# Inverse row sums turned by VectorE and laid out through DRAM, and three banks in turn for turned halves, in an attention kernel on one core

## The edit

VectorE puts the inverses into the first 8 of 32 columns (the rest is cleared once by GpSimd), and turns the 128x32 tile in 32x32 blocks. SyncE stores the four blocks to DRAM and, once they are there, reads each head's row of 256 back onto 32 partitions as `divisor`. GpSimd's spread, TensorE's two transposes and ScalarE's copy are gone. The value sums have one bank instead of two (TensorE's first value product of a chunk waits until the chunk before is divided, and the division moves from tile 4 to tile 2 of a chunk), and the turned halves take three banks in turn instead of two fixed ones. GpSimd makes the biases of layer 0 in a loop of its own. The constants of the guarded variant that follows `attend` stay as they were.

```diff
@@ -36,11 +36,13 @@
 TILES = CHUNKS * HG * QT
 CT = HG * QT
 INVERT_AT = 3
-DIVIDE_AT = 4
+DIVIDE_AT = 2
 TRAIL = 3
 SCALAR_COPIES = (0, 2, 4)
 FIRST_BIAS = 2
 AHEAD = 3
+T_BANKS = 3
+V_BATCH = 2
 LATE = 2
 FLAGS = TILES
 SLOTS = GROUPS * CHUNKS + LATE
@@ -59,6 +61,7 @@
         self.k = nc.dram_tensor("k_parts", [GROUPS, 2, P, N], F32).ap()
         self.v = nc.dram_tensor("v_rows", [GROUPS, P, NT * P], F32).ap()
         self.o = nc.dram_tensor("attended_t", [SLOTS, P, CHUNK], F32).ap()
+        self.inverses = nc.dram_tensor("inverse_sums", [GROUPS * CHUNKS, HG * QT, P], F32).ap()
         self.flags = nc.dram_tensor("maybe_zero_rows", [P, TILES], F32).ap()
         self.x1 = nc.dram_tensor("x_between", [B, N, D], F32).ap()
 
@@ -408,14 +411,14 @@
         else:
             maybe_zero = m.sb("maybe_zero", [P, TILES])
         probs = m.sb("probs", [P, 2, HG, NT, CHUNK])
-        row_sums = m.sb("row_sums", [P, 2, QT, HG])
-        inverse = m.sb("inverse", [P, 2, QT, HG])
+        row_sums = m.sb("row_sums", [P, 2, HG, QT])
+        inverse = m.sb("inverse", [P, 2, HD])
+        inverse_t = m.sb("inverse_t", [P, 2, HD])
         divisor = m.sb("divisor", [P, 2, CHUNK])
-        inverse_wide = m.sb("inverse_wide", [P, 2, QT, HG, HD])
         out_t = m.sb("out_t", [P, 2, CHUNK])
         s_ps = m.ps("s_ps", [P, 2, N])
-        t_ps = m.ps("t_ps", [P, 2, HALF])
-        o_ps = m.ps("o_ps", [P, 2, HALF])
+        t_ps = m.ps("t_ps", [P, T_BANKS, HALF])
+        o_ps = m.ps("o_ps", [P, HALF])
 
         ident_loaded = m.sem("ident_loaded")
         qk_loaded = [m.sem(f"qk_loaded{j}") for j in range(HG)]
@@ -430,8 +433,10 @@
         high_copied = m.sem("high_copied")
         pv_done = m.sem("pv_done")
         inverted = m.sem("inverted")
-        spread = m.sem("spread")
-        taken = m.sem("taken")
+        inverse_turned = m.sem("inverse_turned")
+        inverse_stored = m.sem("inverse_stored")
+        divisor_loaded = m.sem("divisor_loaded")
+        cleared = m.sem("cleared")
         out_ready = m.sem("out_ready")
         out_stored = [m.sem(f"out_stored{i}") for i in range(2)]
         if layer == 0:
@@ -448,6 +453,7 @@
         QK_IN = 16 * 8
         LAST = GROUPS * TILES
         LAST_CHUNK = GROUPS * CHUNKS
+        BLOCKS = P // HD
 
 
         scalar_high = [sum(t % CT in SCALAR_COPIES for t in range(n)) for n in range(CT + 1)]
@@ -468,7 +474,7 @@
             t = n % TILES
             keys = slice(half * NT // 2, (half + 1) * NT // 2)
             return engine_copy(probs[:, t // CT % 2, t // QT % HG, keys, t % QT * P:(t % QT + 1) * P],
-                               t_ps[:, half].rearrange("p (k n) -> p k n", k=NT // 2))
+                               t_ps[:, (2 * n + half) % T_BANKS].rearrange("p (k n) -> p k n", k=NT // 2))
 
         block = ctx.enter_context(nc.Block())
 
@@ -490,6 +496,18 @@
             def store(d):
                 sp.wait_ge(out_ready, d + 1)
                 sp.dma_start(scratch.o[d + LATE], out_t[:, d % 2]).then_inc(out_stored[d % 2], 16)
+            def store_inverse(d):
+                sp.wait_ge(inverse_turned, d + 1)
+                for a in range(BLOCKS):
+                    sp.dma_start(scratch.inverses[d, :, a * HD:(a + 1) * HD], inverse_t[a * HD:a * HD + HG * QT, d % 2]).then_inc(inverse_stored, 16)
+            def load_divisor(d):
+                sp.wait_ge(inverse_stored, 16 * BLOCKS * (d + 1))
+                for j in range(HG):
+                    sp.dma_start(divisor[j * HD:(j + 1) * HD, d % 2].rearrange("p (u n) -> p u n", u=QT),
+                                 scratch.inverses[d, j * QT:(j + 1) * QT].partition_broadcast(HD)).then_inc(divisor_loaded, 16)
 
             load_qk(0, 0)
             load_adj(0, 0)
@@ -507,11 +525,15 @@
                 r, c = cc // CHUNKS, cc % CHUNKS
                 b = r // KD
                 for j in range(HG):
-                    if j == HG // 2 and cc >= 2:
-                        store(cc - 2)
                     if c == CHUNKS - 1 and r + 1 < GROUPS:
                         sp.wait_ge(scored, r * TILES + c * CT + (j + 1) * QT)
                         load_qk(r + 1, j)
+                    if j == 0 and cc >= 2:
+                        store(cc - 2)
+                    if j == 1 and cc:
+                        store_inverse(cc - 1)
+                    if j == 2 and cc:
+                        load_divisor(cc - 1)
                 if c == 0 and r % KD == 1 and b < B - 1:
                     sp.wait_ge(negated, r * TILES)
                     for q in range(NT):
@@ -519,8 +541,10 @@
                 if c == 1 and 1 <= r < GROUPS - 1:
                     sp.wait_ge(pv_done, r * CHUNKS)
                     load_v(r + 1)
-            for d in range(LAST_CHUNK - 2, LAST_CHUNK):
-                store(d)
+            store(LAST_CHUNK - 2)
+            store_inverse(LAST_CHUNK - 1)
+            load_divisor(LAST_CHUNK - 1)
+            store(LAST_CHUNK - 1)
             for i in range(2):
                 sp.wait_ge(out_stored[i], 16 * (LAST_CHUNK // 2))
             if layer == 1:
@@ -530,12 +554,6 @@
 
         @block.gpsimd
         def _(pool):
-            def spread_inverse(d):
-                pool.wait_ge(inverted, d + 1)
-                if d >= 2:
-                    pool.wait_ge(pv_done, d - 1)
-                nc.gpsimd.tensor_copy(inverse_wide[:, d % 2], inverse[:, d % 2].unsqueeze(3).broadcast_to([P, QT, HG, HD])).then_inc(spread, 1)
             def make_bias(b, q):
 
                 k = b * NT + q - FIRST_BIAS
@@ -552,20 +570,17 @@
 
             for sem in spent:
                 pool.sem_clear(sem)
+            nc.gpsimd.memset(inverse[:], 0.0).then_inc(cleared, 1)
             if layer == 0:
                 pool.wait_ge(beta_loaded, 16)
                 pool.wait_ge(first_ready, FIRST_BIAS)
-            for cc in range(LAST_CHUNK + 1):
-                r, c = cc // CHUNKS, cc % CHUNKS
-                b, turn = cc // (KD * CHUNKS), cc % (KD * CHUNKS)
-                if layer == 0 and b < B:
-                    if cc < CHUNKS - 1:
-                        for u in range(QT):
-                            make_bias(0, (cc + 1) * QT + u)
-                    elif b + 1 < B and turn >= CHUNKS and turn < CHUNKS + NT:
-                        make_bias(b + 1, turn - CHUNKS)
-                if cc:
-                    spread_inverse(cc - 1)
+                for q in range(FIRST_BIAS, NT):
+                    make_bias(0, q)
+                for b in range(1, B):
+                    for q in range(NT):
+                        pool.wait_ge(negated, ((b - 1) * KD + 1) * TILES + q * CT)
+                        make_bias(b, q)
 
         @block.scalar
         def _(act):
@@ -573,13 +588,7 @@
                 t = n % TILES
                 act.wait_ge(negated, n + 1)
                 nc.scalar.activation(rows[:, n % 4], rows[:, n % 4], ACT.Exp, bias=neg_max[:, n // TILES % 2, t:t + 1], scale=-1.0,
-                                     accum_out=row_sums[:, n // CT % 2, n % QT, n // QT % HG:n // QT % HG + 1]).then_inc(exp_done, 1)
-            def take(d):
-                act.wait_ge(pv_done, d + 1)
-                if d >= 2:
-                    act.wait_ge(out_ready, d - 1)
-                nc.scalar.activation(divisor[:, d % 2], o_ps[:, d % 2, CHUNK:], ACT.Copy).then_inc(taken, 1)
+                                     accum_out=row_sums[:, n // CT % 2, n // QT % HG, n % QT:n % QT + 1]).then_inc(exp_done, 1)
 
             if layer == 0:
                 for q in range(FIRST_BIAS):
@@ -599,10 +608,6 @@
                 if n % CT in SCALAR_COPIES:
                     act.wait_ge(high_turned, n + 1)
                     copy(nc.scalar.copy, n, 1).then_inc(high_copied_s, 1)
-                if n % CT == 0 and cc >= 2:
-                    take(cc - 2)
-            for d in range(LAST_CHUNK - 2, LAST_CHUNK):
-                take(d)
 
         @block.vector
         def _(dve):
@@ -622,13 +627,16 @@
 
             def invert(d):
                 dve.wait_ge(exp_done, (d + 1) * CT)
-                nc.vector.reciprocal(inverse[:, d % 2], row_sums[:, d % 2]).then_inc(inverted, 1)
+                nc.vector.reciprocal(inverse[:, d % 2, 0:HG * QT], row_sums[:, d % 2].rearrange("p j u -> p (j u)")).then_inc(inverted, 1)
+                dve.wait_ge(inverted, d + 1)
+                nc.vector.transpose(inverse_t[:, d % 2], inverse[:, d % 2]).then_inc(inverse_turned, 1)
 
             def divide(d):
-                dve.wait_ge(taken, d + 1)
+                dve.wait_ge(pv_done, d + 1)
+                dve.wait_ge(divisor_loaded, 16 * HG * (d + 1))
                 if d >= 2:
                     dve.wait_ge(out_stored[d % 2], 16 * (d // 2))
-                nc.vector.tensor_tensor(out_t[:, d % 2], o_ps[:, d % 2, 0:CHUNK], divisor[:, d % 2], ALU.mult).then_inc(out_ready, 1)
+                nc.vector.tensor_tensor(out_t[:, d % 2], o_ps[:, 0:CHUNK], divisor[:, d % 2], ALU.mult).then_inc(out_ready, 1)
 
```

(39 more changed lines are left out.)

## The computation

```python
h = relu(layernorm(x))                       # (8, 1024, 384)
q, k, v = heads(h @ Wq + bq), heads(h @ Wk + bk), heads(h @ Wv + bv)
# layer 0
s = q @ k.T / sqrt(32) + beta * adj;  s = where(adj > 0, s, -9e15)
x = x + merge_heads(softmax(s) @ v)
# layer 1, on relu(layernorm(x)) of the new x
s = q @ k.T * 384 ** -0.5 + adj;      s = where(all(s == 0, row), -inf, s)
x = x + merge_heads(nan_to_num(softmax(s)) @ v) @ Wo.T + bo
```

## The kernel as it stood

| quantity | value |
| --- | --- |
| median time, three runs | 4130.3 us |
| profiled execution, its own time | 4131.11 us |
| its span | 4129.6 us |
| TensorE (PE) busy | 3924.2 us, 95% |
| ScalarE (ACT) busy | 3136.0 us, 76% |
| VectorE (DVE) busy | 3038.9 us, 74% |
| GpSimd (POOL) busy | 790.3 us, 19% |
| 200 us of layer 1 (2700 to 2900) | PE 200.00, ACT 186.90, DVE 161.23 us busy; 110 GB/s moved |
| granted TensorE clock, whole span | 0.976 |

### Its profile

One profiled execution on the slowest core, in us unless ns is written; L12 is line 12 of the kernel. 1 busy time (PEld: TensorE's weight loads), 2 busy tenths in 40 slices (PEclk: granted clock), 3 DMA queues, 4 the chain that ended last, 5 costly groups with the idle time before them and its releaser, 6 DMA issues. The chain is left out here.

```text
span 4129.6 us, 86188 instructions
## 1 busy us (share of the span) xinstructions
PE 3924.2 (95%) x32136; PEld 2884.9 (70%) x32136; DVE 3038.9 (74%) x5554; ACT 3136.0 (76%) x5776; POOL 790.3 (19%) x481
## 2 busy tenths in 40 slices
PE   7996999999999999999699979999999999999968
PEld 6885666666666666666488866667666676676658
DVE  5664677877777878787566668788888888878755
ACT  3233898989898989899422259999999999999951
POOL 0002743443434352520000000000000000000016
PEclk9998999999999999999799999999999999999989
DMA  5556333333424242432377754334343333342328
GB/s 201 226 233 199 94 95 105 91 117 85 128 68 136 61 136 68 128 80 77 130 276 284 277 168 130 94 107 109 97 131 95 104 97 110 91 134 63 97 97 285
DMA packets 212735, 547.54 MB, mean 133 GB/s; under 512 B 34385, under 2 KB 91633, under 8 KB 212369
## 3 DMA queue, kind: packets, MB, share of 16 engines
q1 hardware_dynamic: 199202, 487.50, 38.3%
q0 software_dynamic: 13168, 55.05, 4.0%
HBM read 366.24 MB, written 176.18 MB: 131 GB/s over the span
## 5 line engine op out<-in xcount | busy, mean ns | idle before, releaser
L620 DVE CUSTOM_DVE_ANT_0 rows_attend<-s_ps_attend,bias_attend 128x1024 f32<-128x1024 f32 x1536 | 1838.9, 1216 | 67.9 <-PE s_ps_attend L683 47.1
L575 ACT ACTIVATE rows_attend<-rows_attend,neg_max_attend 128x1024 f32<-128x1024 f32 x1536 | 1798.5, 1171 | 49.2 <-DVE neg_max_attend L620 30.6
L695 PE MATMUL t_ps_attend<-ident_attend,rows_attend 128*128 128x128 f32 x12288 | 1647.5, 276 | 3.2 <-ACT probs_attend L470 3.0
L695 PEld LDWEIGHTS t_ps_attend<-ident_attend,rows_attend 128*128 128x128 f32 x12288 | 1383.7, 141 | 363.3 <-issue 229.2
L470 ACT COPY probs_attend<-t_ps_attend 128x512 f32<-128x512 f32 x2112 | 1190.2, 594 | 231.0 <-PE t_ps_attend L695 191.9
L683 PE MATMUL s_ps_attend<-k_st_attend,q_st_attend 128*128 128x512 f32 x3072 | 1113.6, 444 | 54.9 <-DMA k_st_attend<-k_parts 41.2
L470 DVE COPY probs_attend<-t_ps_attend 128x512 f32<-128x512 f32 x960 | 662.8, 690 | 626.7 <-PE t_ps_attend L695 626.7
L708 PE MATMUL o_ps_attend<-probs_attend,v_attend 128*32 128x256 f32 x12288 | 821.1, 385 | 0.0
L683 PEld LDWEIGHTS s_ps_attend<-k_st_attend,q_st_attend 128*128 128x128 f32 x3072 | 467.9, 192 | 295.3 <-issue 233.8
L537 POOL COPY inverse_wide_attend<-inverse_attend 128x256 f32<-128x256 f32 x192 | 77.2, 402 | 2360.7 <-DVE inverse_attend L625 2360.6
L708 PEld LDWEIGHTS o_ps_attend<-probs_attend,v_attend 128*32 128x32 f32 x12288 | 321.0, 109 | 261.3 <-issue 128.0
(11 more groups left out here) (48 smaller groups left out, 1607.8 us busy)
## 6 DMA issues: line engine op xcount, KB each, us to landing
q_st_attend<-q_parts SPq DMA_DIRECT2D x768, 128.0 KB, 3.0
k_st_attend<-k_parts SPq DMA_DIRECT2D x768, 128.0 KB, 3.4
bias_attend<-in_adj SPq DMA_DIRECT2D x128, 512.0 KB, 7.6
q_parts<-parts_project SPq DMA_DIRECT2D x48, 1024.0 KB, 3.9
k_parts<-parts_project SPq DMA_DIRECT2D x48, 1024.0 KB, 3.9
x_project<-in_x POOLq DMA_DIRECT2D x18, 1536.0 KB, 7.5
v_rows<-v_out_project SPq DMA_DIRECT2D x32, 768.0 KB, 4.3
v_attend<-v_rows SPq DMA_DIRECT2D x48, 512.0 KB, 3.5
```

Source lines behind the costliest of these rows:

```text
L575: nc.scalar.activation(rows[:, n % 4], rows[:, n % 4], ACT.Exp, bias=neg_max[:, n // TILES % 2, t:t + 1], scale=-1.0, accum_out=row_sums[: ...
L620: nc.vector.tensor_tensor_reduce(out=rows[:, n % 4], in0=s_ps[:, n % 2], in1=bias[:, b % 2, q], scale=-1.0, scalar=BIG, op0=ALU.add, op1=A ...
L695: last = nc.tensor.transpose(t_ps[:, half, k * P:(k + 1) * P], rows[:, n % 4, half * HALF + k * P:half * HALF + (k + 1) * P], ident[:])
```

## A guess before measuring

The prediction took TensorE to bound both attention layers. Transposes 38, GpSimd waits 35, and banks with ScalarE's copy 5, less 5 for DMA stalls, gave 73 us less: 4057 us, range 4005 to 4105.

## Measured

The kernel now needs 3.4% less time.

The change made the kernel faster: 3991.91 us (median of four runs, 3988.9 to 3995.53) against 4131.55 us in the same comparison, a ratio of 0.9662 (95% interval 0.9645 to 0.9679), 139.6 us less. The forecast was 4057 us, in a range of 4005 to 4105.

What follows compares the result with a forecast made beforehand.

Steps and rivals of the forecast that it cites:

- TensorE bounds both attention layers: Both attention layers: TensorE busy all of a 200 us stretch of layer 1, ScalarE and VectorE with slack.
- The third bank brings little: TensorE's turns: only 3.2 us idle before them, so little can come back; 5 us allowed together with ScalarE's lost copy.
- The waits for GpSimd give 35 us: Layer 0, GpSimd's spread behind the making of a bias: TensorE loses 34.7 us in nine waits, 35 us taken off.
- TensorE's two transposes in a chunk give 38 us: Between a chunk's values and the next score: transposes cost 0.20 us, not their 0.44 us length; 38 us over 192 chunks.
- The moved division has no gain of its own: VectorE's division of a chunk: no gain counted, only a possible cost from waiting for two DMA trips in series.
- Two DMA trips fit into a chunk, and one value bank holds nobody up: Inverse's path: trips take about 7 us of some 16 available; the division fits the 2.96 us before a chunk's first values.
- The stalls that 5 us were allowed for: Where key, query or adjacency loads crowd the divisor's DMA queue: stalls, in all about 5 us lost.
- The way in which the kernel would have become slower: Last chunk of 48 groups: late divisor stalls TensorE 3 us each (144 us), about 4200 us; chance of slower 0.08.
- ScalarE's lost copy is slack: ScalarE's copy of 256 columns: its loss only adds slack; 5 us allowed together with the third bank.

## Review

### Why the gain was twice the forecast

The forecast was 73 us and the gain 139.6 us. The direction was right; the time lies below the range. The main cause of the miss is the third bank for turned halves (the two halves in which TensorE transposes, or turns, each tile of probabilities), taken as worth about 5 us together with ScalarE's relief. With the change in place but the turned halves in two banks the kernel took 4047.7 us instead of 3991.9, so the bank gives 55.8 us. In another setting (the old way of the inverse, the division at tile 2 of a chunk) a third bank together with a single value bank took the time from 4067.9 to 4011.7 us, 56.2 us.

The whole gain in steps that the runs measured, each kernel against the one ahead of it:

| step | time | gain |
| --- | --- | --- |
| before | 4132.1 to 4132.7 us | |
| division at tile 2, divisor taken first, all else as before | 4067.9 us | 64.3 us |
| and three banks for turned halves, one for values | 4011.7 us | 56.2 us |
| and the inverse by VectorE and DRAM, GpSimd and TensorE freed (the changed kernel) | 3991.9 us | 19.8 us |

The last two steps can be done in the other order with the same prices: the inverse's new way, with the single value bank, brings 4067.9 to 4047.7 us (20.2) and the third bank the rest. Two of the three take no work away: they change the order and when a bank is free. About 43 us of the first step can be had in another way: with the old kernel's GpSimd spreading the inverse ahead of making a bias, and nothing else changed, the time is 4088.8 us, 43.3 less.

Point by point:

- **TensorE bounds both attention layers.** Right. In 1200 us of layer 1 it is shown busy for 1200.0 us before and 1199.4 after, and what shortened its stream shortened the time.
- **The third bank brings little, because TensorE stood idle only 3.2 us ahead of its turns.** This step failed. The number was that of the matmuls, whose ends are modelled; it cannot show a gap that the model fills. The weight loads of the same turns stood idle 363.3 us, 229.2 of them with no event named, and that row was on the page; the list of waits counts 772 such gaps, four to a chunk. With three banks the 229.2 us are 1.4. With two banks TensorE's turn of a tile must wait for the copies of the tile just before; in a pair read from the trace before, its weights are loaded 0.57 us after those of the score ahead, and from score to values the stream takes 1.67 us. With three banks the weights follow after 0.35 us and the stretch takes 1.51 us. Not every pair loses as much: over layer 1 the stretch from the score ahead of a batch of values to the score behind it takes 2.57 to 2.68 us with two banks and 2.51 to 2.53 with three, and chunks last 15.90 and 15.61 us in the mean. The 0.29 us between, in 192 chunks, are the 56 us that the runs measured. That it is the wait and not the bank was shown by three banks with the waits of two: 4048.0 us, the same as with two. The Trainium skill (Perfetto Trace Analysis, Identifying the Most-Contended Engine) says that matmul busy time is a poor measure of TensorE's headroom and that the share of its weight loads, beside the rate of useful arithmetic (MFU), is a better one. This trace agrees: matmuls stayed at 95% of the span while weight loads rose from 70 to 73%. Under Optimization Strategy the same page says that a gap which repeats steadily on the engine that should be full can mean too few buffers in SBUF or PSUM; 772 gaps, four to a chunk, that one more bank removes are such a case.
- **The waits for GpSimd give 35 us.** Right in kind, undersized: taking away 30.6 us of these waits alone gave 43.3 us. The clock is what the forecast left out. At each of seven waits of 3.7 to 5.3 us TensorE's granted clock fell to 0.50 (1.2 GHz), for 34.0 us in all, in which TensorE was busy for 27.3; half of these, 13.7 us, is what they cost, an estimate that with the 30.6 us comes to 44.3. Without these waits the clock in that part of layer 0 is 1.00, in the changed kernel too. The layers agree: of the 140.4 us of the changed kernel 92.6 lie in layer 0, which makes biases, and 47.8 in layer 1, which makes none.
- **TensorE's two transposes in a chunk give 38 us (192 times 0.20).** Oversized. With division and banks already in place, dropping them and the last 9.2 us of waits for GpSimd gave 19.8 us. At their own place they gave what was forecast: in layer 1 the stretch of the stream that held them fell from 2.71 to 2.51 us. More than half of that was lost again just behind, most of it in one place: TensorE, free of the transposes, arrives at the second score of a chunk before VectorE has the maximum of the tile two before, which that score needs. It then follows the first score after 1.44 us in the mean, where it took 1.35 with the transposes still there, and in most chunks it starts 0.06 us after the maximum. The weight loads' list of waits does not show this loss. It names VectorE's maximum 197 times and 101.7 us, but nearly all of that is the pause of 0.41 us behind a batch of values, which stood ahead of the transposes before and delays no start: values to score is 1.00 us with either name on it.
- **The moved division has no gain of its own.** It was seen only as a possible cost. In the old kernel, moving it and ScalarE's copy of the divisor forward gave 64.3 us: the store of the chunk before waits for the division, the adjacency loads of the next batch entry stand behind that store, the first bias waits for them, and GpSimd's spread waits for the bias. The waits for GpSimd shrank from 34.7 to 5.2 us and the seven stretches at half the clock vanished. In the changed kernel the spread no longer exists, so this 43 us share is not to be counted twice. The other 21 us fell in both layers (9.8 in layer 1), in the turns of tiles 1 and 3 of a chunk; which part belongs to VectorE's order and which to ScalarE's was not tried apart.
- **Two DMA trips fit into a chunk, and one value bank holds nobody up.** Right. The divisor landed 1.9 us after the issue of its loads, 3.8 at most, and TensorE's values waited for the division twice, 1.3 us in all. The stalls that 5 us were allowed for do not show: TensorE's scores waited 34.8 us for key loads, against 41.2 before. The way in which the kernel would have become slower, a divisor stuck behind key and query loads, did not occur.
- **ScalarE's lost copy is slack.** Right: with a copy of the same size put back at its old place the time was 3991.3 against 3991.9 us.

The three terms forecast as 38, 35 and 5 us were about 15, 43 and 56, and a fourth of some 21 us was missing. The 15 is an estimate: chunks of layer 1 last 15.68 us with the three banks and the early division but the old way of the inverse, and 15.60 us in the changed kernel (1200 us, 146 and 144 matmuls to a chunk, 11177 and 11079 of them counted), 0.08 us each, 192 times. The largest error is the bank's: 56 us against 5.

### What to carry to other kernels

When a row says that TensorE's matmuls never stood idle, look at its weight loads for the same operation, and count the gaps: a number that is a multiple of the loop count marks something that recurs, even when no event is named. It is a candidate and not yet a loss. The 772 gaps of the turns hid 56 us; the pause of 0.41 us behind each batch of values is there in every kernel of this case and moves no start. So compare the distance between starts in a pair that waits and one that cannot. When you price a wait of some microseconds, look at the granted clock around it too: 30.6 us of waits took 43 us with them. And before pricing a freed engine, ask in what order it works: swapping two pieces of work on GpSimd gave 43 us, and moving a division two tiles forward, with its copy, gave 64 us (the same 43 among them), more than the new data path itself.

### What was not expected of the hardware

A wait of TensorE that is over before its matmuls are shown to be idle still costs time, because the weight loads behind it come late. The matmuls of the turns showed 2.1 us of waits for ScalarE's copies with two banks, and taking away the early waits, with the third bank that allows it, saved 55.8 us. The Trainium skill (TensorE: Matmul & The Clock Gate, Step-by-step: what each phase is for) says that TensorE can pull weight loads ahead of matmuls in flight; the trace is in line with it: without the wait the first weights of a turn are loaded at 2704.97, 0.39 us before the end shown for the score's matmuls (2704.65 and 0.71 long); with it, at 3006.59, they come 0.17 us before that end.

A wait of TensorE costs more than its length when the clock falls with it. Each of the seven waits of 3.7 to 5.3 us for GpSimd in layer 0 goes with a stretch at a granted clock of 0.50, and with the waits gone the clock stayed at 1.00.

DMA through DRAM was quicker than its queue's load suggested: 768 loads of 32 KB landed after 1.9 us in the median, while loads of 128 KB in the same queue took 2.7 and 3.1 us.
